# Experts of a fused attention and mixture-of-experts layer: written out batch by batch, every second unit accumulated on ScalarE and GpSimd, inverse roots as powers on GpSimd

**Profiler page.** One profiled execution on the slowest core, in us unless ns is written; L12 is line 12 of the kernel. 1 busy time (PEld: TensorE's weight loads), 2 busy tenths in 40 slices (PEclk: granted clock), 3 DMA queues, 4 the chain that ended last, 5 costly groups with the idle time before them and its releaser, 6 DMA issues.

```text
span 396.7 us, 14408 instructions
## 1 busy us (share of the span) xinstructions
PE 366.2 (92%) x4734; PEld 266.3 (67%) x4734; DVE 355.3 (90%) x1305; ACT 296.9 (75%) x566; POOL 232.2 (59%) x204
## 2 busy tenths in 40 slices
PE   6566899999999999999999999999899986999994
PEld 2223577777777777777877778778699943566663
DVE  5878889999999999999999999999987789899996
ACT  1676988899888898899988989899864363455551
POOL 8105577767677677767777677774660023455553
PEclk9889999999999999999999999999999989899998
DMA  8499543455334543455334543455000000000003
GB/s 195 87 219 230 141 90 81 90 120 114 80 80 104 118 96 80 87 111 118 81 80 101 117 100 80 86 117 147 10 3 2 3 0 2 0 0 0 0 0 107
DMA packets 42477, 32.51 MB, mean 82 GB/s; under 512 B 10033, under 2 KB 41937, under 8 KB 42449
## 3 DMA queue, kind: packets, MB, share of 16 engines
q1 hardware_dynamic: 42448, 32.14, 36.8%
HBM read 5.85 MB, written 1.05 MB: 17 GB/s over the span
## 4 chain that ended last, share of the span: by engine, by line
PE 72%; DVE 15%; issue 7%; ACT 3%; DMA 1%; SPq 1%; DVEq 1%; ACTq 0%
PE bank L968 10%; PE bank L969 10%; PE bank L970 10%; PE bank L1073 7%; PE bank L1059 7%; PE bank L1060 7%; PE bank L1087 4%; PE bank L1089 4%; PE bank L1088 4%; PE bank L1127 4%; PE bank L1061 3%; DVE arena L770 3%; DVE arena L946 2%; DVE arena L786 1%; DVE arena L778 1%
## 5 line engine op out<-in xcount | busy, mean ns | idle before, releaser
L424 POOL TENSOR_TENSOR arena<-arena 128x512 f16<-128x512 f32 x152 | 179.7, 1192 | 79.3 <-ACT arena L531 68.8
L968 PE MATMUL bank<-arena 128*128 (+3 forms) x528 | 119.3, 260 | 12.1 <-DVE arena L936 5.1
L969 PE MATMUL bank<-arena 128*128 (+3 forms) x528 | 120.7, 261 | 0.0
L770 DVE CUSTOM_DVE_ANT_0 arena<-bank,arena 128x128 bf16<-128x128 f32 (+3 forms) x256 | 117.5, 487 | 2.4 <-issue 2.1
L970 PE MATMUL bank<-arena 128*128 (+3 forms) x528 | 118.4, 260 | 0.0
L524 ACT ACTIVATE arena<-bank 128x512 f32<-128x512 f32 x160 | 95.4, 597 | 19.8 <-PE bank L1061 18.7
L531 ACT ACTIVATE arena<-arena 128x512 f16<-128x512 f32 x128 | 81.3, 635 | 0.0
L1059 PE MATMUL bank<-arena 128*128 128x128 f16 (+3 forms) x256 | 76.7, 299 | 0.7 <-ACT arena L524 0.6
L1060 PE MATMUL bank<-arena 128*128 128x128 f16 (+3 forms) x256 | 73.3, 299 | 0.0
L968 PEld LDWEIGHTS bank<-arena 128*128 128x128 f16 (+1 forms) x528 | 51.9, 99 | 31.6 <-DVE arena L786 7.0
L441 POOL TENSOR_TENSOR arena<-arena 128x512 f16<-128x512 f32 x32 | 37.1, 1159 | 56.6 <-ACT arena L624 49.8
(11 more groups left out here) (97 smaller groups left out, 585.6 us busy)
## 6 DMA issues: line engine op xcount, KB each, us to landing
arena<-arena SPq DMA_DIRECT2D x64, 192.0 KB, 2.8
arena<-arena SPq DMA_DIRECT2D x64, 128.0 KB, 2.4
arena<-arena SPq DMA_DIRECT2D x64, 64.0 KB, 2.4
arena<-in_L_attn_x_dram SPq DMA_DIRECT2D x4, 256.0 KB, 4.0
arena<-in_L_ffn_up_proj_dram SPq DMA_DIRECT2D x2, 512.0 KB, 5.4
out_dram<-arena SPq DMA_DIRECT2D x4, 256.0 KB, 2.3
arena<-in_L_attn_Q_w_dram SPq DMA_DIRECT2D x1, 512.0 KB, 5.2
arena<-in_L_attn_K_w_dram SPq DMA_DIRECT2D x1, 512.0 KB, 4.5
```

Of the source, the lines that this page charges most:

```text
L424: g.tensor_tensor(Pl[:, n[1] % 2, u, :], P32[:, (5 * n[1] + u) % 4, :], Ph[:, n[1] % 2, u, :], ALU.subtract).then_inc(pl_done, 1)
L770: v.tensor_tensor_reduce(junk[:, idx % 2, first:first + n], sn_b[idx % 2][:, first:first + n], mask[:, S - n:S], -1.0 / SC, 3e38, ALU.add, ...
L968: pe.matmul(dst, ah, bh, start=first, stop=False)
L969: pe.matmul(dst, ah, bl, start=False, stop=False)
```

**Old kernel.**

- median of 3 executions: 398.93 us (398.37 to 399.13)
- the profiled execution: 398.56 us, span 396.7 us
- TensorE (PE) busy: 366.2 us, 92% of the span
- VectorE (DVE) busy: 355.3 us, 90%
- ScalarE (ACT) busy: 296.9 us, 75%
- GpSimd (POOL) busy: 232.2 us, 59%
- mean granted TensorE clock: 0.979

**Computes.**

```python
def ffn(x):                                     # x: (4, 512, 128), already normalised
    xt = x.reshape(-1, 128)
    probs = softmax(einsum("nh,eh->ne", xt, router_w))
    scores, idx = top_k(probs, 2)
    scores = scores / sum(scores, axis=-1, keepdims=True)
    gate = zeros((N, 8)).at[arange(N)[:, None], idx].add(scores)
    h = einsum("nh,ehd->end", xt, up_proj)      # (8, N, 256)
    hidden = silu(h[..., :128]) * h[..., 128:]
    out_e = einsum("end,edh->enh", hidden, down_proj)
    return einsum("ne,enh->nh", gate, out_e)

x = x + attention(layernorm(x))                 # 16 heads of 64
x = x + ffn(layernorm(x))
```

**Change tried.** The loop over the experts is unrolled on all five engines, and its order is turned: all eight experts of batch 0 come first, then those of batch 1, and so on (unit n is expert n % 8 of batch n // 8). `up` of units 0 and 1 is placed among the last parts of the output projection. The second layer norm, transposition and router of batches 2 and 3, the residual sum of batch 3 and the second chain of gates are spread over units 3 to 16.

Every second unit (odd ones, except the last) is no longer accumulated by VectorE: ScalarE multiplies the bank of `down` by the gate into an SBUF buffer (`gated`, four instructions), and GpSimd adds the buffer to x1 (`add`). The order of the sums within a batch stays fixed, so each sum waits for the one before it, whichever engine does it. The square root (ScalarE) and reciprocal (VectorE) of the second norm become one power of -0.5 on GpSimd, and all the four batches are normalised on ScalarE. The low part of the down weights is made by GpSimd, from weights that ScalarE scales in an extra pass. The SiLU table is loaded ahead of the first unit. The output leaves in halves of a batch as soon as a batch is complete.

```diff
...
@@ -151,11 +152,14 @@
         g1 = [f32(gl_at + 8 * TILES * E + i * TILES, TILES) for i in range(6)]
-        assert gl_at + 8 * TILES * E + 6 * TILES < at[0] and stack_at + 2 * TILES * P + P <= src_at
+        part_at = gl_at + 8 * TILES * E + 6 * TILES
+        part = f32(part_at, 2, QT, P)
+        assert part_at + 8 * P <= at[0] and stack_at + 2 * TILES * P + P <= src_at
         OUT_BANK = [0, 4, 0, 4]
-        ROUT_BANK = [5, 4]
-        X2_BANK = [2, 3, 6, 7]
+        ROUT_BANK = [5, 5]
+        X2_BANK = [2, 3, 4, 4]
+        SILU_BANK, UP_BANK, DOWN_BANK = [1, 0], [2, 3], [6, 7]
         XT_BANK = [6, 7, 2, 3]
...
@@ -249,18 +255,16 @@
-        def pipeline_moe(eng, step, lag, between=None):
-            for c in range(B + 1):
-                if between:
-                    between(c)
-                step((0, c))
-            with eng.Fori(1, E - 1) as e:
-                for c in range(1, B + 1):
-                    step((e, c))
-            for c in range(1, B + lag):
-                step((E - 1, c))
+        def on_act(m):
+            return m % 2 == 1 and m != UNITS - 1
+        def adds(m):
+            return sum(on_act(i) for i in range(m))
+        def accs(m):
+            return QT * (m - adds(m))
...
@@ -371,10 +375,12 @@
             for b in range(B):
-                sp.wait_ge(acc_done, 4 * B * (E - 1) + 4 * (b + 1))
-                sp.dma_start(out_t[:, QT * b:QT * b + QT, :], x1[:, QT * b:QT * b + QT, :]).then_inc(out_done, 16)
-            sp.wait_ge(out_done, 16 * B)
+                sp.wait_ge(add_done, adds(E * (b + 1)))
+                for h in range(2):
+                    sp.wait_ge(acc_done, accs(E * (b + 1)) - 2 + 2 * h)
+                    tiles = slice(QT * b + 2 * h, QT * b + 2 * h + 2)
+                    sp.dma_start(out_t[:, tiles, :], x1[:, tiles, :]).then_inc(out_done, 16)
+            sp.wait_ge(out_done, 32 * B)
...
@@ -433,15 +440,41 @@
-            def moe(n):
-                if live(n):
-                    pool.wait_ge(hh_done, count(n, 1, 1))
-                    wait(pool, dn_mm, count(n, 1, -3))
-                    g.tensor_tensor(hl[:, n[1] % 4, :], h32[:, n[1] % 2, :], hh[:, n[1] % 4, :],
-                                    ALU.subtract).then_inc(hl_done, 1)
-            pipeline_moe(pool, moe, 0)
+            def inverse_root(b):
+                tiles = slice(QT * b, QT * b + QT)
+                pool.wait_ge(stat2_done, 9 * (b + 1))
+                g.tensor_tensor(rstd[:, tiles], rstd[:, tiles], minus_half, ALU.pow).then_inc(rs2_done, 1)
+            def hlow(n):
+                pool.wait_ge(hh_done, n + 1)
+                wait(pool, dn_mm, n - 3)
+                g.tensor_tensor(hl[:, n % 4, :], h32[:, n % 2, :], hh[:, n % 4, :],
+                                ALU.subtract).then_inc(hl_done, 1)
+            def add(m):
+                b = m // E
+                pool.wait_ge(part_done, QT * adds(m + 1))
+                pool.wait_ge(acc_done, accs(m))
+                wait(pool, add_done, adds(m))
+                tiles = x1[:, QT * b:QT * b + QT, :]
+                g.tensor_tensor(tiles, part[:, m // 2 % 2, :, :], tiles, ALU.add).then_inc(add_done, 1)
+            pool.wait_ge(half_done, 1)
+            inverse_root(0)
+            raw, hi, lo = LATER[3]
+            pool.wait_ge(w2s_done, 1)
+            g.tensor_tensor(lo.rearrange("p a n -> p (a n)"), raw, hi.rearrange("p a n -> p (a n)"),
+                            ALU.subtract).then_inc(w2p_done, 1)
+            inverse_root(1)
+            for n in range(UNITS + DOWN):
+                if n == 4:
+                    inverse_root(2)
+                if n == 6:
+                    inverse_root(3)
+                if n >= DOWN and on_act(n - DOWN):
+                    add(n - DOWN)
+                if n < UNITS:
+                    hlow(n)
...
@@ -505,13 +538,21 @@
                 if c == STEPS + 5:
-                    root(0, stat2_done, sd2_done)
-                    normalise(0, x1, xn2, rs2_done, ln2_done)
+                    normalise2(0)
+            def normalise2(b):
+                act.wait_ge(nm2_done, b + 1)
+                for t in range(QT * b, QT * b + QT):
+                    a.activation(xn2[:, t, :], x1[:, t, :], ACT.Identity, bias=mv[:, t, 0:1],
+                                 scale=rstd[:, t:t + 1]).then_inc(ln2_done, 1)
...
                 a.activation(dst.rearrange("p a n -> p (a n)"), raw, ACT.Identity, scale=WS).then_inc(w2h_done, 1)
+                if i == 3:
+                    act.wait_ge(w2h_done, 4)
+                    a.activation(raw, raw, ACT.Identity, scale=WS).then_inc(w2s_done, 1)
...
@@ -605,38 +646,49 @@
-            root(1, stat2_done, sd2_done)
-            normalise(1, x1, xn2, rs2_done, ln2_done)
+            def silu(n):
+                act.wait_ge(up_mm, 2 * n + 1)
+                wait(act, h_done, n - 1)
+                a.activation(sil[:, n % 2, :], bank[SILU_BANK[n % 2]][:, :], ACT.Silu, scale=1.0 / WS).then_inc(sil_done, 1)
+            def hhigh(n):
+                act.wait_ge(h_done, n + 1)
+                wait(act, dn_mm, n - 3)
+                a.activation(hh[:, n % 4, :], h32[:, n % 2, :], ACT.Identity).then_inc(hh_done, 1)
+            def gated(m):
+                e, b = m % E, m // E
+                act.wait_ge(dn_mm, m + 1)
+                wait(act, add_done, adds(m) - 1)
+                act.wait_ge(gate_done, 1 + b // 2)
+                for t in range(QT):
+                    a.activation(part[:, m // 2 % 2, t, :], bank[DOWN_BANK[m % 2]][:, P * t:P * t + P], ACT.Identity,
+                                 scale=G[0][:, QT * b + t, e:e + 1]).then_inc(part_done, 1)
+            a.activation(dummy[:, 1:2], dummy[:, 1:2], ACT.Silu).then_inc(table_done, 1)
+            normalise2(1)
             x2_high(0)
-            x2_high(1)
-            root(2, stat2_done, sd2_done)
-            x2_high(2)
-            root(3, stat2_done, sd2_done)
-            def silu(n):
-                act.wait_ge(up_mm, count(n, 2, 1))
-                wait(act, h_done, count(n, 1, -1))
-                a.activation(sil[:, n[1] % 2, :], bank[n[1] % 2][:, :], ACT.Silu, scale=1.0 / WS).then_inc(sil_done, 1)
-            def hhigh(n):
-                act.wait_ge(h_done, count(n, 1, 1))
-                wait(act, dn_mm, count(n, 1, -3))
-                a.activation(hh[:, n[1] % 4, :], h32[:, n[1] % 2, :], ACT.Identity).then_inc(hh_done, 1)
-            def moe(n):
-                if live(n):
+            for n in range(UNITS + DOWN):
+                if n == 5:
+                    normalise2(2)
+                if n == 8:
+                    normalise2(3)
+                if n < UNITS:
                     silu(n)
-                if number(n) == 1:
-                    x2_high(B - 1)
-                if number(n) == 2:
+                if n == 0:
+                    x2_high(1)
+                if n == 2:
                     gate_tanh(0)
-                m = minus(n, 1)
-                if live(m):
-                    hhigh(m)
-                if number(n) == 4:
+                if 1 <= n <= UNITS:
+                    hhigh(n - 1)
+                if n == 7:
+                    x2_high(2)
+                if n == 10:
+                    x2_high(3)
+                if n == 15:
                     gate_tanh(1)
-            pipeline_moe(act, moe, 1)
+                if n >= DOWN and on_act(n - DOWN):
+                    gated(n - DOWN)
...
@@ -715,7 +767,8 @@
                     residual(0)
-                    inverse(0, sd2_done, rs2_done)
+                    moments(0)
+                    negated_mean(0)
...
@@ -753,8 +807,18 @@
                                        1.0 / (WS * WS), xres[:, tiles, :], ALU.mult, ALU.add).then_inc(x1_done, 1)
+            def moments(b):
                 dve.wait_ge(x1_done, b + 1)
                 statistics(b, x1, stat2_done)
+            def negated_mean(b):
+                tiles = slice(QT * b, QT * b + QT)
+                dve.wait_ge(rs2_done, b + 1)
+                v.scalar_tensor_tensor(mv[:, tiles, 0], mv[:, tiles, 0], -1.0, rstd[:, tiles],
+                                       ALU.mult, ALU.mult).then_inc(nm2_done, 1)
...
@@ -910,55 +979,57 @@
             links[0] += E
-            inverse(1, sd2_done, rs2_done)
-            later_low(3)
+            def mult(n):
+                dve.wait_ge(up_mm, 2 * n + 2)
+                wait(dve, hl_done, n - 1)
+                dve.wait_ge(sil_done, n + 1)
+                v.tensor_tensor(h32[:, n % 2, :], bank[UP_BANK[n % 2]][:, :], sil[:, n % 2, :],
+                                ALU.mult).then_inc(h_done, 1)
+            def accumulate(m):
+                e, b = m % E, m // E
+                if e == 0:
+                    dve.wait_ge(gate_done, 1 + b // 2)
+                dve.wait_ge(dn_mm, m + 1)
+                wait(dve, acc_done, accs(m))
+                wait(dve, add_done, adds(m))
+                for t in range(QT):
```

(170 more changed lines are left out.)

**Effect.** About level: a run takes 0.45% more time than it did.

| | before | after |
|---|---|---|
| median of 20 executions | 398.4 us (397.23 to 399.88) | 400.3 us (399.19 to 401.66) |
| the profiled execution | 398.56 us, span 396.7 us | 400.93 us, span 399.1 us |
| VectorE busy | 355.3 us | 341.4 us |
| ScalarE busy | 296.9 us | 313.7 us |
| GpSimd busy | 232.2 us | 256.6 us |

The ratio after to before is 1.0045 (95% interval 1.0034 to 1.0057): the change costs about 1.9 us, where 3.4 us less were forecast.

What follows compares the result with a forecast made beforehand. TensorE was taken to bound the steady experts, VectorE's queue their start. The sum 398.9 - 6 (idle time and clock) + 2 (ScalarE) + 1 (end) gave about 395.9 us, put at 395.5 us, range 391.5 to 400.0 us.

Steps and rivals of the forecast that it cites:

- of the 8.9 us of idle time and lowered clock, six were to be won: Start of the experts: TensorE's 5.9 us idle plus the lowered clock's cost, at most 8.9 us winnable, 6 us expected.
- the risk that the second chain of gates could stall TensorE again: Among the experts: a reason given for expecting only 6 us of at most 8.9 us; no size of its own.
- the clock's cost: Start of the experts: granted clock of 0.83, 0.97 and 0.86 costs 1.4, 0.2 and 1.4 us, counted as winnable.
- ScalarE was to cost 2 us in the steady stretch: Steady experts: ScalarE needs 4.1 us a pair of units against TensorE's 3.9 us; 2 us allowed over 15 pairs.
- four gated instructions at 1.65 us: ScalarE, each gated unit: some 1.65 us, as four instructions of that shape take, within 4.1 us a pair.
- GpSimd was to fit with 3.5 us a pair: Steady experts: GpSimd needs three 1159 ns operations a pair of units, 3.5 us, and fits.
- The end was to take 1 us more: Kernel's end: last sums, 4.81 us on VectorE alone, pass through ScalarE and GpSimd, costing 1 us more.
- The halved last store: Kernel's end: halving the last store gives back little of the 1 us added there.
- Its starting point, 398.9 us: Whole kernel: the time before the change, 398.9 us, from which the gains and costs were counted.
- The strongest way to a slower kernel: Experts: down, ScalarE, GpSimd, VectorE chain sets 4.4 us a pair, costing 7.5 us, giving 401.4 us; any slower result 0.14.

**Why the prediction was wrong.**

The main cause first. The change is 1.9 us slower because handing every second unit's sum to ScalarE and GpSimd costs 2.0 us (with all sums back on VectorE the kernel took 398.33 us instead of 400.3 us), and making the first inverse roots and the down weights' low part with GpSimd costs 1.1 us (with these undone, 399.24 us). Against these 3.1 us the rest of the change, the new order above all, wins only 1.3 us (397.26 us with both undone, against 398.52 us before). The three figures add up to 1.8 us, the measured loss within 0.1 us. Each is uncertain by about 1 us (an estimate from the spread of the executions). The traces show the losses without that noise: 1.05 us at the first norm, and with the sums handed over 0.97 us ahead of the last SiLU and 1.3 us behind it.

**The step that failed: of the 8.9 us of idle time and lowered clock, six were to be won.** It alone turns the sign. The prediction named the risk that the second chain of gates could stall TensorE again, but let all that stayed cost only 2.9 us, as if norms and gates that are spread over many units hid behind TensorE's matmuls. From the first transposition of a normalised batch to the last SiLU TensorE was idle for 5.95 us before, and for 6.30 us with the new order and the sums and first norms as before. The work was moved, and it kept blocking. Each engine takes its list in order: when VectorE waits for a root or works through a chain of gates, the product of the next unit stands behind it, and TensorE, which may run two units ahead, stops. Leaving out the second chain of gates in the changed kernel gave back 2.15 us, nearly the 2.3 us that TensorE was seen waiting there. Putting the norms, transpositions, routers and gates one unit further on cost 5.9 us and took TensorE's idle time from 5.4 to 11.0 us; one of the waits behind it is ScalarE's, 3.94 us instead of 2.29 us, ahead of a SiLU. How much work is in a list does not settle the time; what stands behind each wait does.

**The clock was a part of the same step.** What the order won in the traces is not idle time but clock: that stretch is 2.3 us shorter, with TensorE busy 2.7 us less at a granted clock of 1.00 instead of 0.96. (Another 0.5 us is won after the last sum, where the store is halved, and 0.9 us is lost again outside the traced span, from a cause that stays open.) But the prediction added the clock's cost to the idle time as if both could be won. Two executions of the changed kernel's experts, which differ only in their last units, took 79.6 and 79.7 us for that stretch, one granted 0.83 for 10 us of it and the other 1.00 throughout: TensorE was busy 1.5 us longer in the first and idle 1.5 us less. Where another engine held TensorE, the lowered clock cost nothing.

**ScalarE was to cost 2 us in the steady stretch. This step failed too, in the other direction: the pace is unchanged.** It priced four gated instructions at 1.65 us, as four normalising instructions take that have a bias as well as a scale from memory and read SBUF; the gated ones have the scale alone, read PSUM, and four of them took 1.15 us. Which of the two differences makes them shorter was not separated. ScalarE's work for a pair is then 3.6 us, and TensorE stayed at 10.00 of 10 us, 3.93 us a pair. What is left of the step is 0.4 us, once: the SiLU of an odd unit, the last one too, starts 2.34 us after the one before it instead of 1.96 us, because it stands behind the gated instructions.

**GpSimd was to fit with 3.5 us a pair. True and beside the point.** The additions took 1273 ns instead of the 1159 ns assumed, 3.6 us a pair, and fit. But GpSimd's work is not free for VectorE. Next to a GpSimd operation, VectorE's instructions that read two inputs from SBUF took as long as that operation had left to run: 2.08 us instead of 0.16 us for 4 elements beside the down weights' low part, and 1.17, 1.08 and 1.19 us in the second gates, where the same instructions took 0.22 to 0.23 us in the first gates of the same kernel, with GpSimd idle. With the sums off GpSimd the two parts of that chain took 2.5 and 2.6 us instead of 3.9 and 3.6 us. The Trainium skill, "GPSIMD Engine Reference", section "8. Key points", says that GpSimd's SBUF interfaces are shared with VectorE, with contention for VectorE instructions in a two-port mode or with two SBUF inputs. By that rule, the trace agrees: a reduction in the same chain, with one input, took 0.22 us in the midst of a GpSimd operation, and the subtraction with one of its inputs in PSUM 0.23 us.

**The end was to take 1 us more. Right in kind and nearly in size:** from the last SiLU to the last sum 7.4 us instead of 6.15 us, of which VectorE waits 2.33 us for GpSimd's last addition. The halved last store, of which little was expected, gave back 0.45 us. With only the last units' sums back on VectorE the end took 6.4 us and the kernel 399.29 us, 1.0 us less. So about half of what the handed-over sums cost lies at the end. The other half, 0.97 us in the traces, lies ahead of it: 0.37 us is the late last SiLU, about 0.55 us is lost between units 12 and 14, ahead of the second gates, from a cause that was not isolated, and at most 0.4 us beside the first part of the slowed gates; against these, the changed kernel was 0.25 us ahead at unit 12.

**What the prediction left out: the first norm.** The power on GpSimd was not priced at all. It takes 1.02 us for 4 elements a partition, its result goes to VectorE, whose next instruction was stretched to 2.08 us, and behind that stands the division of the last attention output, for which TensorE waited 0.81 us. The first transposition of a normalised batch came 1.05 us later (start offset taken off), and undoing this gave 1.1 us. ScalarE's extra pass of 1.06 us over the down weights mostly filled a gap; it put the norm off by 0.13 us.

**The sum of the losses was right by luck.** The prediction took off 2 us for ScalarE and 1 us for the end, 3 us in all, and 3.1 us were measured; but the 2 us did not come, and the first norms' 1.1 us and the sums' loss ahead of the end, which it did not have, stood in their place. Its starting point, 398.9 us, was the median of three executions; twenty gave 398.4 us.

**The strongest way to a slower kernel, as it was put** (a chain through two banks setting the pace at 4.4 us a pair, 401.4 us in all) did not happen: the pace stayed at 3.93 us. The kernel got slower by another way.

**What to carry to other kernels.**

Idle time of the main engine that comes from waits in another engine's list is won only by what no longer stands ahead of that engine's urgent work: before counting it as a gain, write down for each moved instruction what it waits for and what stands right behind it. Do not add the cost of a lowered clock to idle time that another engine causes. Handing work to a helper that is idle is priced by three things and not by its busy share: the extra hops at the end of the kernel, where nothing hides them; the slowing of VectorE's two-input SBUF instructions beside GpSimd; and what queues behind the helper's result. When a change has several parts, undo each alone and all together: here a gain of 1.3 us was hidden under 3.1 us of losses.

**What the runs showed of the hardware.**

A power of two tensors of 128x4 float32 on GpSimd took 1.02 us, the square root on ScalarE 0.21 us and the reciprocal on VectorE 0.18 us.

A 4-element VectorE instruction with two SBUF inputs beside a GpSimd operation of 2.13 us took 2.08 us and ended 0.02 us after it. Instructions of 64 elements, started 0.1 to 0.2 us after GpSimd operations of 1.16 to 1.27 us, took 1.08 to 1.19 us. For such an instruction the delay is what is left of the other's run and has nothing to do with its own size. It is not two-input instructions alone: the addition of a constant to 128x4 elements, with one SBUF input, took 0.43 us instead of 0.17 us in the changed kernel and ended 0.01 us after the GpSimd operation beside it, while a reduction with one input kept its 0.22 us.

Four ScalarE instructions of 128x128 from PSUM with a scale from memory took 1.15 us, four from SBUF with scale and bias from memory 1.65 us.

In the first 40 us the same code ran at a granted clock of 0.83 from 10 to 30 us in one execution and at 0.54 and 0.61 in another, and the second was 1.7 us behind at the end of it, nearly as much as the change under study.
